# Experts of a hybrid block: loads on semaphores of their own, and the second product in three single-pass terms

### What is the reference?

```python
buf = zeros((n_exp, cap, d)).at[idx, safe_pos].add(where(keep[:, None], xf, 0.0))
h = relu(einsum('ecd,edh->ech', buf, W1) + b1[:, None, :])      # 16 x 512 x 256 by 256 x 1024
y = einsum('ech,ehd->ecd', h, W2) + b2[:, None, :]              # 16 x 512 x 1024 by 1024 x 256
out = where(keep[:, None], y[idx, safe_pos] * gate[:, None], 0.0)
x = x + out
```

### What does the change do?

It acts in `experts`. Rows with their biases, W1 and W2 are loaded on semaphores of their own, each as soon as its buffer is free, in a loop written out over the 16 experts, as GpSimd's now is. GpSimd also splits W2 into high and low parts, and forms the row numbers for the scatter that VectorE formed before. ScalarE writes bias and ReLU back into the PSUM bank and then copies the high part to SBUF; VectorE subtracts it from the bank to give the low part. The second product takes three terms (high by high, high by low, low by high) in float32r. The result is formed in PSUM, without the tile `y`. The hidden tile and the halves of W2 have one buffer each. The semaphores on which scattered rows land are made once for the whole program and handed to the stages; outside `experts` nothing else is changed.

```diff
@@ -931,7 +932,7 @@
                         token_rows(n)
 
 
-def experts(nc, c, tag, buf, w1, b1, w2, b2, tokens):
+def experts(nc, c, landed, tag, buf, w1, b1, w2, b2, tokens):
 
     ident = c["ident"]
     primed = []
@@ -951,54 +952,78 @@
         rows = sb("rows", [P, 2, TILES, ROW])
         rowsT = sb("rowsT", [P, 2, 2, DC, CAP], F32R)
         w1_halves = sb("w1_halves", [P, 2, 2, DC, HID], F32R)
-        hT = sb("hT", [P, 2, HC, CAP])
-        y = sb("y", [P, 2, TILES, D])
+        w2_halves = sb("w2_halves", [P, 2, HC, D], F32R)
+        hT = sb("hT", [P, 2, HC, CAP], F32R)
         out = sb("out", [P, 2, TILES, D])
         spare = sb("spare", [P, 1])
         number = sb("number", [P, 2, TILES], U32)
         ps = ctx.enter_context(nc.psum_tensor(f"{tag}_ps", [P, 8, 512], F32))
-        loaded = [sem(f"loaded{u}") for u in range(2)]
+        rows_in = [sem(f"rows_in{u}") for u in range(2)]
+        w1_in = [sem(f"w1_in{u}") for u in range(2)]
+        w2_in = [sem(f"w2_in{u}") for u in range(2)]
         rowsT_full = sem("rowsT_full")
         rowsT_ready = sem("rowsT_ready")
         rowsT_low = sem("rowsT_low")
         w1_step = sem("w1_step")
         h_full = sem("h_full")
         h_ready = sem("h_ready")
+        h_high = sem("h_high")
+        h_low = sem("h_low")
+        w2_step = sem("w2_step")
         y_full = sem("y_full")
         y_ready = sem("y_ready")
         out_ready = sem("out_ready")
         number_ready = sem("number_ready")
         spared = sem("spared")
-        out_stored = [sem(f"out_stored{u}", software=True) for u in range(2)]
+        out_stored = landed
+        primed.extend((s, True) for s in out_stored)
         prime(nc, primed)
         block = ctx.enter_context(nc.Block())
         buf_t = buf.rearrange("(e t p) d -> e p t d", p=P, t=TILES)
         w1_t = w1.rearrange("e (c p) h -> e p c h", p=P)
         w2_t = w2.rearrange("e (j p) d -> e p j d", p=P)
-        LOADS = 5
 
         @block.sync
         def _(sp):
-            def load(e, u):
-                for dst, src in ((rows[:, u], buf_t[bass.ds(e, 1)].rearrange("a p t d -> p (a t) d")),
-                                 (w1_sb[:, u], w1_t[bass.ds(e, 1)].rearrange("a p c h -> p (a c) h")),
-                                 (b1_sb[:, u], b1[bass.ds(e, 1)].rearrange("a p j -> p (a j)")),
-                                 (w2_sb[:, u], w2_t[bass.ds(e, 1)].rearrange("a p j d -> p (a j) d")),
-                                 (b2_sb[:, u], b2[bass.ds(e, 1), :].broadcast_to([P, D]))):
-                    sp.dma_start(dst, src).then_inc(loaded[u], 16)
-
-            for u in range(2):
-                load(u, u)
-            with sp.Fori(0, EXPERTS // 2 - 1) as i:
-                for u in range(2):
-                    sp.wait_ge(out_ready, START + TILES * (2 * i + u + 1))
-                    load(2 * i + u + 2, u)
+            def load_rows(e):
+                u = e % 2
+                if e >= 2:
+                    sp.wait_ge(number_ready, START + e - 1)
+                    sp.wait_ge(out_ready, START + TILES * (e - 1))
+                sp.dma_start(rows[:, u], buf_t[e]).then_inc(rows_in[u], 16)
+                sp.dma_start(b1_sb[:, u], b1[e]).then_inc(rows_in[u], 16)
+                sp.dma_start(b2_sb[:, u], b2[e:e + 1, :].broadcast_to([P, D])).then_inc(rows_in[u], 16)
+
+            def load_first(e):
+                if e >= 2:
+                    sp.wait_ge(w1_step, START + 2 * (e - 1))
+                sp.dma_start(w1_sb[:, e % 2], w1_t[e]).then_inc(w1_in[e % 2], 16)
+
+            def load_second(e):
+                if e >= 2:
+                    sp.wait_ge(w2_step, START + 2 * (e - 1))
+                sp.dma_start(w2_sb[:, e % 2], w2_t[e]).then_inc(w2_in[e % 2], 16)
+
+            load_first(0)
+            load_rows(0)
+            load_second(0)
+            load_first(1)
+            load_rows(1)
+            load_second(1)
+            load_first(2)
+            for e in range(2, EXPERTS):
+                load_rows(e)
+                load_second(e)
+                if e + 1 < EXPERTS:
+                    load_first(e + 1)
 
         @block.gpsimd
         def _(pool):
-            def split(e, u, n):
-
-                pool.wait_ge(loaded[u], START + 16 * LOADS * n)
+            def split_first(e):
+                u = e % 2
+                pool.wait_ge(w1_in[u], START + 16 * (e // 2 + 1))
+                if e >= 2:
+                    pool.wait_ge(h_full, START + HC * (e - 1))
                 apart(pool, c)
                 whole = w1_sb[:, u].rearrange("p c h -> p (c h)")
                 high, low = (w1_halves[:, u, half].rearrange("p c h -> p (c h)") for half in range(2))
@@ -1006,8 +1031,24 @@
                 pool.wait_ge(w1_step, START + 2 * e + 1)
                 pool.tensor_tensor(low, whole, high, ALU.subtract).then_inc(w1_step, 1)
 
+            def split_second(e):
+                pool.wait_ge(w2_in[e % 2], START + 16 * (e // 2 + 1))
+                if e:
+                    pool.wait_ge(y_full, START + TILES * e)
+                whole = w2_sb[:, e % 2].rearrange("p j d -> p (j d)")
+                high, low = (w2_halves[:, half].rearrange("p j d -> p (j d)") for half in range(2))
+                pool.tensor_copy(high, whole).then_inc(w2_step, 1)
+                pool.wait_ge(w2_step, START + 2 * e + 1)
+                pool.tensor_tensor(low, whole, high, ALU.subtract).then_inc(w2_step, 1)
+
+            def number_rows(e, u):
+                pool.wait_ge(rows_in[u], START + 48 * (e // 2 + 1))
+                if e >= 2:
+                    pool.wait_ge(out_stored[u], 16 * TILES * (e // 2))
+                pool.tensor_copy(number[:, u, :], rows[:, u, :, ID]).then_inc(number_ready, 1)
+                pool.wait_ge(number_ready, START + e + 1)
+
             def scatter(e, u):
-                pool.wait_ge(number_ready, START + e + 1)
                 pool.wait_ge(out_ready, START + TILES * (e + 1))
                 pool.wait_ge(spared, START + e)
                 pool.tensor_tensor(spare[:, :], c["power"][:, 0:1], c["power"][:, 0:1], ALU.mult).then_inc(spared, 1)
@@ -1016,15 +1057,16 @@
                                             out[:, u, t, :], None,
                                             bounds_check=NTOK - 1, oob_is_err=False).then_inc(out_stored[u], 16)
 
-            for u in range(2):
-                split(u, u, 1)
-            with pool.Fori(0, EXPERTS // 2 - 1) as i:
-                for u in range(2):
-                    pool.wait_ge(h_full, START + HC * (2 * i + u + 1))
-                    split(2 * i + u + 2, u, i + 2)
-                    scatter(2 * i + u, u)
-            for u in range(2):
-                scatter(EXPERTS - 2 + u, u)
+            split_first(0)
+            split_second(0)
+            split_first(1)
+            for e in range(EXPERTS):
+                number_rows(e, e % 2)
+                if e + 1 < EXPERTS:
+                    split_second(e + 1)
+                scatter(e, e % 2)
+                if e + 2 < EXPERTS:
+                    split_first(e + 2)
             for u in range(2):
                 pool.wait_ge(out_stored[u], 16 * TILES * EXPERTS // 2)
 
@@ -1041,7 +1083,7 @@
         def _(pe):
             def turn_rows(e, u, n):
 
-                pe.wait_ge(loaded[u], START + 16 * LOADS * n)
+                pe.wait_ge(rows_in[u], START + 48 * n)
                 pe.wait_ge(rowsT_low, START + 2 * e)
                 for k in range(DC):
                     for t in range(TILES):
@@ -1052,10 +1094,7 @@
                 pe.wait_ge(rowsT_low, START + 2 * e + 2)
                 pe.wait_ge(w1_step, START + 2 * e + 2)
                 for j in range(HC):
-                    if j < 4:
-                        pe.wait_ge(h_ready, START + HC * e)
-                    else:
-                        pe.wait_ge(h_ready, START + HC * e + j - 3)
+                    pe.wait_ge(h_low, START + HC * e + max(j - 3, 0))
                     terms = [(a, b, k) for a, b in ((0, 0), (0, 1), (1, 0)) for k in range(DC)]
                     for a, b, k in terms:
                         last = pe.matmul(ps[:, 2 + j % 4, :], w1_halves[:, u, a, k, j * P:(j + 1) * P],
@@ -1063,15 +1102,18 @@
                     last.then_inc(h_full, 1)
                 if more:
                     turn_rows(e + 1, 1 - u, n + u)
-                pe.wait_ge(h_ready, START + HC * (e + 1))
+                pe.wait_ge(w2_step, START + 2 * e + 2)
                 for t in range(TILES):
                     if t < 2:
-                        pe.wait_ge(y_ready, START + TILES * e)
+                        pe.wait_ge(out_ready, START + TILES * e)
                     else:
-                        pe.wait_ge(y_ready, START + TILES * e + t - 1)
-                    for j in range(HC):
-                        last = pe.matmul(ps[:, 6 + t % 2, 0:D], hT[:, u, j, t * P:(t + 1) * P], w2_sb[:, u, j, :],
```

(52 more changed lines are left out.)

### Where does the old version spend its time?

How to read it: one execution, slowest core, us unless ns; L and a number is a source line. 1 busy time by engine, 2 the same in 40 slices (tenths; PEclk the granted TensorE clock), 3 DMA queues, 4 the chain that set the end, 5 groups by cost and what they waited for, 6 DMA issues and landing times. The chain is left out here.

```text
span 3543.4 us, 53044 instructions
## 1 busy us (share of the span) xinstructions
PE 2925.1 (83%) x19328; PEld 2113.7 (60%) x19328; DVE 1843.6 (52%) x3708; ACT 1338.6 (38%) x2331; POOL 1436.3 (41%) x1718
## 2 busy tenths in 40 slices
PE   2899999999999986799992119989898969499998
PEld 1455555555555554678872117868686859488876
DVE  1266667767776665123334858393939345223332
ACT  1566655656666642122220105242524224122221
POOL 2755666666656641234432422010101115424333
PEclk9999999999999997899996559999999989699999
DMA  8400010111001010443332343231414079433342
GB/s 283 138 25 31 31 31 31 31 32 60 31 31 31 25 35 32 137 146 129 131 130 76 132 138 90 73 115 60 128 51 136 2 227 301 149 123 127 132 140 82
DMA packets 225223, 339.84 MB, mean 96 GB/s; under 512 B 37367, under 2 KB 133753, under 8 KB 223472
## 3 DMA queue, kind: packets, MB, share of 16 engines
q1 hardware_dynamic: 187856, 248.75, 22.2%
q10 hardware_dynamic: 20768, 42.21, 3.6%
q0 software_dynamic: 16384, 45.99, 3.5%
HBM read 206.70 MB, written 134.82 MB: 96 GB/s over the span
## 5 line engine op out<-in xcount | busy, mean ns | idle before, releaser
L382 POOL TENSOR_SCALAR a_e<-a_e 128x512 f32<-128x512 f32 x640 | 411.2, 643 | 114.2 <-ACT a_e L690 64.1
L1073 PE MATMUL e_ps<-e_w,e_hT 128*128 128x256 f32 x2048 | 447.7, 379 | 1.6 <-ACT e_hT L1091 1.6
L908 DVE TENSOR_TENSOR a_weight<-a_ps,keep 128x512 int32<-128x512 int32 x640 | 396.6, 682 | 88.3 <-PE a_ps L505 88.3
L690 ACT ACTIVATE a_e<-a_ps 128x512 f32<-128x512 f32 x640 | 330.2, 603 | 258.1 <-PE a_ps L480 257.8
L1073 PEld LDWEIGHTS e_ps<-e_w,e_hT 128*128 128x128 f32 x2048 | 386.6, 190 | 54.1 <-ACT e_hT L1091 2.4
L1091 ACT ACTIVATE e_hT<-e_ps,e_b 128x512 f32<-128x512 f32 x256 | 176.5, 690 | 591.0 <-PE e_ps L1061 591.0
L1061 PE MATMUL e_ps<-e_rowsT,e_w_halves 128*128 128x512 f32 x1536 | 365.9, 398 | 10.0 <-POOL e_w_halves L1007 10.0
L684 ACT ACTIVATE a_weight<-a_weight 128x2048 f32<-128x2048 f32 x160 | 305.4, 1909 | 105.2 <-DVE a_weight L908 105.2
L1061 PEld LDWEIGHTS e_ps<-e_rowsT,e_w_halves 128*128 128x128 f32 x1536 | 292.3, 190 | 72.4 <-issue 10.8
L1103 DVE TENSOR_TENSOR e_rowsT<-e_ps,e_rowsT 128x512 fp32r<-128x512 f32 x64 | 41.2, 686 | 468.0 <-ACT e_rowsT L1084 468.0
L1406 POOL TENSOR_TENSOR s_tbd<-s_qv,head_of 128x2048 f32<-128x2048 f32 x8 | 30.8, 3873 | 549.9 <-ACT s_qv L1634 549.9
(11 more groups left out here) (231 smaller groups left out, 5435.8 us busy)
## 6 DMA issues: line engine op xcount, KB each, us to landing
e_w<-in_w SPq DMA_DIRECT2D x64, 1024.0 KB, 9.1
rows<-a_blank ACTq DMA_DIRECT2D x2, 16512.0 KB, 86.7
e_rows<-rows SPq DMA_DIRECT2D x32, 1032.0 KB, 5.3
s_hb<-hT SPq DMA_DIRECT2D x64, 512.0 KB, 4.0
yT<-s_yts SPq DMA_DIRECT2D x64, 256.0 KB, 2.1
o_yT<-yT SPq DMA_DIRECT2D x16, 1024.0 KB, 7.4
a_x<-in_x SPq DMA_DIRECT2D x16, 512.0 KB, 4.6
a_xres<-in_x SPq DMA_DIRECT2D x16, 512.0 KB, 4.3
```

Source lines behind the costliest of these rows:

```text
L382: pool.tensor_scalar(unit, unit, HIGH, LOW, ALU.min, ALU.max).then_inc(clip_step, 1)
L690: act.activation(e_ring[:, G % E_RING, r, :], ps[:, unit_no["E", n, g, r] % BANKS, :], ACT.Exp, scale=0.25).then_inc(exp_done, 1)
L908: dve.tensor_tensor(w_ring[:, G % W_RING, r, :].bitcast(I32), ps[:, unit_no["W", n, g, r] % BANKS, :].bitcast(I32), keep[:, KEEP[g % 5], : ...
L1073: last = pe.matmul(ps[:, 6 + t % 2, 0:D], hT[:, u, j, t * P:(t + 1) * P], w2_sb[:, u, j, :], start=(j == 0), stop=(j == HC - 1))
```

### How long did it take before?

| | |
|---|---|
| median of 3 runs | 3550.78 us (3549.9 to 3552.11) |
| profiled execution | 3545.13 us, span 3543.4 us |
| TensorE, matmul | 2925.1 us busy (83%) |
| TensorE, weight load | 2113.7 us (60%) |
| VectorE | 1843.6 us (52%) |
| GpSimd | 1436.3 us (41%) |
| ScalarE | 1338.6 us (38%) |
| DMA | mean 96 GB/s over the span |

### What did the forecast say?

The prediction took TensorE to bound both expert stages: 32 x (1.5 + 1.45) = 94 us, less some 10 us, plus 4 us for stage starts, gives 88 us off 3550.8, so 3463 us, range 3405 to 3520.

### Did it help?

New time over old: 0.9611, so faster.

The changed kernel takes 3414.24 us against 3551.45 us: a ratio of 0.9611, 95% interval 0.9592 to 0.963, 137 us or 3.9% faster. The forecast was 3463 us with a range of 3405 to 3520. One of the four executions of the changed kernel took 5694.35 us; it is left out of the ratio, and no trace shows what held it up.

A forecast was written before the change was run, and what follows sets the result against it.

The forecast's parts named there:

- TensorE sets the pace of an expert: Both expert stages: TensorE bounds the time, one expert taking 27.55 us before the change.
- Price of a pass of the second product: Second product, 96 passes of 256 columns: 130 ns each, 12.5 us instead of 13.98, a gain of 1.5 us per expert.
- the forecast's own row: First product, 512 columns: 11.26 us / 48 = 235 ns a pass, so 117 ns at half the columns if the weight load hides.
- The danger named, a weight load of 190 ns that can't be hidden: Second product weight-bound at 18.2 us, 4.2 us longer per expert less 1.45, time about 3640 us; chance of slower 0.11.
- The wait for the loads: Ahead of the transposes: rows load 11 us ahead, so the 1.75 us wait goes, less 0.3 us: 1.45 us per expert.
- the 0.3 us charged for new semaphores: Expert loads: cost of the new semaphores, taken off the 1.75 us wait saved per expert.
- 10 us off for waits that vary and for stalls of the new chain: Expert stages: some 10 us off the 94 us, as not every expert waited that long and the new chain stalls sometimes.
- Starts of the stages, 4 us in all: Start of each expert stage: begins after one load instead of five, adding 4 us to the gain.
- GpSimd has room: GpSimd in the expert stages: two low parts of 4.6 us each per expert, with copies and scatters, leave room in 25 us.

### Why the prediction had the direction right, the reason for one gain wrong and the size too small

The main cause of the gain is twofold, and both parts lie on TensorE's path. The second product in three single-pass terms takes 11.59 us per expert instead of 13.63; with it alone put back to plain float32 the kernel took 3489.8 us, 76 us more. The load of the bias b2 no longer stands behind 2 MB of weights; with the loads alone put back into their old order the kernel took 3478.4 us, 64 us more. That the two add up to 140 us, near the 137 measured, is in part chance: in the expert stages alone the traces show 83 and 65 us, 148 together, where the change brought 129. Some 11 of these 65 us are a lower granted clock after the waits, which the kernel before didn't have within a stage; the rest of the difference stays open. With a plain second product in both, the loads were worth 46 us in the expert stages.

**TensorE sets the pace of an expert: right.** In 280 us of the changed stage it was busy for all of 280 us.

**Price of a pass of the second product: right kind, 8% too high.** The forecast took 130 ns, between 117 ns (half of what a pass of 512 columns costs) and the 136 ns of a transpose, and so 12.5 us and a gain of 1.5 us. Measured were 121 ns, 11.59 us and 2.04 us, which is 0.54 us x 32 = 17 us more than forecast. The 136 ns are a misreading: 1.09 us is the busy time of eight records of 0.27 us that overlap, so their starts stand at most some 117 ns apart, (1.09 - 0.27) / 7, and 110 ns where nothing waits. A second slip went the other way and hid part of the miss: the 13.98 us of the old product are a busy time too, and from start to start it took 13.63 us, so that 130 ns would have given a gain of only 1.1 us. Halving the forecast's own row (235 ns / 2 = 117 ns) would have been nearer than the middle. That there is a floor was right: with half the columns left out, a pass still took 112 ns, beside 115 ns read from a product of 32 columns. But floor and streaming don't add up. The Trainium skill, in "TensorE: Matmul & The Clock Gate", section LDWEIGHTS (loading the stationary operand), puts a weight load at its columns divided by 1.2, in ns, which gives an estimate of 107 ns for 128 columns. The 112 ns of the run agree with it within 5 ns.

**The danger named, a weight load of 190 ns that can't be hidden: didn't come.** The records of weight loads still show 192 ns each while a pair of load and matmul ends every 121 ns, so loads overlap each other or the matmuls in the records, and their length is not a price. The group of loads in the changed kernel, 3170 to 3328 us (busy us, mean ns | idle):

```profile
L1115 PEld LDWEIGHTS e_ps<-e_w_halves,e_hT 128*128 128x128 f32 x655 | 79.0, 192 | 0.0
```

**The wait for the loads: right that it goes, wrong about why, and mis-sized.** The forecast said that rows now load as soon as their buffer is free, 11 us ahead of the transposes. They did so before as well: the row load was issued at 3312.81 us, 1.5 us after the second product had ended, and at 3284.79 us, 1.2 us after it, in the changed kernel. What held the transposes was the last load of the five. With all five issued together as before, but rows and biases first, the kernel took 3415.7 us and the wait was gone. The DMA issues show it (issuing queue, count, KB each, median us to landing). Before, 3300 to 3358 us:

```profile
e_b<-in_b SPq DMA_DIRECT2D x2, 128.0 KB, 8.9
```

After, 3283 to 3300 us:

```profile
e_b<-in_b SPq DMA_DIRECT2D x1, 128.0 KB, 6.9
```

Timeline of SyncE's queue for the same load, the last of the five in the kernel before, the third in the changed one:

```profile
3315.14 2.60 SPq L988 DMA_DIRECT2D e_b<-in_b  x1
```

```profile
3285.75 0.43 SPq L995 DMA_DIRECT2D e_b<-in_b  x1
```

Before, b2 was issued at 3315.14 and landed about 8.9 us later, at 3324.0, and the transposes began at 3324.30. After, it was issued at 3285.75 and landed about 6.9 us later, at 3292.7, 1.8 us ahead of the transposes at 3294.48.

The stretch from the start of the first product to that of the second went from 13.92 to 11.70 us, 2.22 us less, where 1.45 us had been forecast. Of that 0.44 us has nothing to do with the loads: with only the second product put back to plain float32, and no wait for a load, the stretch took 12.14 us. That the three terms, taken block by block, would also shorten the steps ahead of them was no term of the forecast. The other 1.78 us are the loads; the idle time of 1.75 us was a fair measure of them, and the 0.3 us charged for new semaphores didn't show. Over both stages the stretches ahead of the second products shrank by 63 us, where 32 x 1.45 - 10 = 36 us had been forecast. That is 27 us more.

**10 us off for waits that vary and for stalls of the new chain: about right for the waits, not needed for stalls.** Within the stages TensorE waited 28 times for 46 us in all, and 32 waits of 1.75 us would have been 56 us. After the change 28 of the 30 periods were alike within 0.02 us, and ScalarE's pair of 1263 ns fits in the 1.36 us of a bank.

**Starts of the stages, 4 us in all: right that they gain, but it hardly shows.** TensorE began 4.2 and 3.6 us sooner after the last scatter, yet outside the expert stages the two traces differ by 1.3 us in all. So the 88 us forecast lacked some 17 us in the second product and 27 us ahead of it and had some 3 us too many at the starts: that gives 129 us, where the two traces differ by 130.5. The range was wide enough to hold the measured time, but the forecast itself missed more than a third of the gain.

**GpSimd has room: right.** It waits for the end of the second product in every expert, 5.2 us each on average (us in total, times, longest):

```profile
POOL e_w_halves L1040 <- PE e_ps L1115: 154.8, 30, 14.1
```

**The loops written out** weren't in the sum. Written out alone in the kernel before they changed the time by a ratio of 0.9988, with an interval that ends at 1.0.

### What carries over to other kernels?

When a consumer waits for several loads, find the one that lands last and look at what is issued ahead of it: moving the two bias loads, one of them 128 KB, ahead of 2 MB of weights on the same queue was worth 64 us here, part of it a lower clock after the waits (some 11 us in the trace). Giving rows and weights semaphores of their own without moving the biases left the wait as it was. For a float32 product of 256 columns three single-pass terms cost less (96 x 121 ns) than plain float32 (64 x 213 ns), but at 128 columns they would hardly be cheaper per pass, as a pass still took 112 ns there. Read the length of a step from the starts of its neighbours, as the busy times of TensorE's groups overlap, and read it over all repetitions: with the loads in their old order one period was 25.4 us and another 27.4. When parts of a change are put back one by one, compare their sum with the whole in the stage itself, as it need not add up (83 + 65 us against 129).

### What did the runs show of the hardware that had not been expected?

- With the loads in their old order the granted clock fell to its 1.2 GHz level seven times within the expert stages, where TensorE paused once per expert for 1.2 to 2.4 us. With the same kind of pause, 1.4 to 1.85 us, it never did so within a stage of the kernel before.
- A pass with new 128 x 128 weights took 227 ns at 512 columns, 121 ns at 256 and 112 ns at 128, all in float32r at a granted clock of 1.00. The Trainium skill, in "TensorE: Matmul & The Clock Gate", section Back-to-back issue gap, gives about 131 ns for 512 columns and 81 ns for 128 in a sustained stream. The traces of this case don't agree, and for this type the measured 227 and 112 ns decide.
- The load of b2, 128 KB, took 2.60 us to issue as the last of five in the expert shown, and 0.43 us as the third. Place alone doesn't explain it: the load of W2 took 0.47 us as the last of five when rows and biases came first, and b2 itself once took 0.51 us as the last in the kernel before.
- VectorE's conversion of four numbers per row took 3.72 us when it ran beside GpSimd's subtraction of 4.61 us and ended with it, and 0.16 us when GpSimd was idle. In the changed kernel VectorE's subtractions out of PSUM kept their 0.69 us beside the same operation. The timeline of the kernel before:

```profile
3298.78 4.61 POOL L1007 TENSOR_TENSOR e_w_halves<-e_w,e_w_halves 128x2048 fp32r<-128x2048 f32 x1
3299.70 3.72 DVE L1112 CAST e_number<-e_rows 128x4 uint32<-128x4 f32 x1
...
3504.96 0.16 DVE L1112 CAST e_number<-e_rows 128x4 uint32<-128x4 f32 x1
```

It stood off the path: TensorE never waited for it within a stage, so that moving it to GpSimd, where it takes 0.2 us, is not what brought the time.
